# Gathers that add to attributes already in the buffer, and VectorE operands in PSUM, in a four-layer graph network

### What is the reference?

```python
# layer 0: three times
agg = segment_sum(x[src], dst); x = relu(concatenate([x, agg * inv]) @ W + b)
# layer 1: attention, 4 heads of 32
alpha = leaky_relu(a_src[src] + a_dst[dst])
alpha = exp(alpha - segment_max(alpha, dst)[dst]); alpha /= segment_sum(alpha, dst)[dst]
out = segment_sum(xh[src] * alpha[:, :, None], dst)
# layer 2: the edge pass
msg = relu(h[src] + edge_attr); aggr = segment_sum(msg, dst)
# layer 3 needs segment_sum(h[src] + edge_attr, dst)
```

### What does the change do?

In `edge_pass`, SP loads the attributes of a turn twice: into `attr`, as before, and into the message buffers of the next turn. The indirect DMAs write the message buffers, of which there are two sets, with an addition. VectorE's addition and its semaphore are gone; ScalarE waits for the gathers themselves. In all three kinds of pass the comparison window moves from SBUF to PSUM, and in `gat_pass` ScalarE writes the weights (`factors`) a second time, to PSUM, from where the multiplication reads them. In `aggregate` the sums of a half share one PSUM bank, and TensorE and VectorE wait for the whole half.

```diff
 # aggregate
-    NB = 2 * GPH
-    bank_of = lambda h, q, k: net.psum[0:high[k], (h * SG + q) % NB * 512 + k * W:(h * SG + q) % NB * 512 + (k + 1) * W]
+    bank_of = lambda h, q, k: net.psum[0:high[k], h * 512 + (k * SG + q) * W:h * 512 + (k * SG + q + 1) * W]
+    window = net.psum[:, 2 * 512:2 * 512 + W]
...
+                        pe.wait_ge(added, n * 2 * GPH + h * SG + SG)
                         for q in range(SG):
-                            pe.wait_ge(added, n * 2 * GPH + h * SG + q + 1 + 2 * GPH - NB)
...
-                        net.window[:, :].unsqueeze(1).broadcast_to([P, ST, W]),
+                        window.unsqueeze(1).broadcast_to([P, ST, W]),
...
-                        dve.wait_ge(summed[h], n * SG + SG + q + 1)
+                        dve.wait_ge(summed[h], n * SG + 2 * SG)
 # edge_pass
+    window = bank(4)[:, 0:W]
-    gathered = [net.pool_sem() for _ in range(2)]
+    gathered = [[net.pool_sem() for _ in range(2)] for _ in range(2)]
...
-                        pool.wait_ge(message[h], n + 1)
+                        pool.wait_ge(laid[k][h], (r * held[k] + (i - k) // 2) * 32 + 32)
                         pool.sem_inc(moved, 1)
                         for t in range(HALF):
                             pool.indirect_dma_start(
-                                rows[h][:, t * D:(t + 1) * D], None, table,
+                                msgs[k][h][:, t * D:(t + 1) * D], None, table,
                                 bass.IndirectOffsetOnAxis(ap=net.index[:, k, h * HALF + t:h * HALF + t + 1], axis=0)
-                            ).then_inc(gathered[h], 16)
+                                compute_op=ALU.add).then_inc(gathered[k][h], 16)
...
+                def turn(i, n, k):                                  # SP
                     for h in range(2):
                         sp.wait_ge(packed[h], n + 1)
+                        bring(attr[h], i, h, attr_loaded[h])
+                        if not isinstance(i, int) or i < NIT - 1:
+                            bring(msgs[1 - k][h], i + 1, h, laid[1 - k][h])
...
-                        act.wait_ge(message[h], n + 2)
+                        act.wait_ge(gathered[k][h], (r * held[k] + (i - k) // 2) * 256 + 256)
                         S.activation(msgs[k][h], msgs[k][h], ACT.Relu).then_inc(relued[h], 1)
...
+                    if not first:                                   # VectorE
+                        dve.wait_ge(gathered[1 - k][1], (r * held[1 - k] + (i - 2 + k) // 2) * 256 + 256)
                     stage_index(net, i + 1 if first else dve.snap(i + 1), 1 - k).then_inc(index_ready, 1)
                     for h in range(2):
-                        dve.wait_ge(gathered[h], n * 256 + 256)
-                        dve.wait_ge(attr_loaded[h], n * 32 + 32)
-                        V.tensor_tensor(msgs[k][h], rows[h], attr[h], ALU.add).then_inc(message[h], 1)
 # gat_pass
+    factors, window = bank(2)[:, 0:P], bank(3)[:, 0:W4]
...
                     S.activation(ring[s][:, :, D:D + H], u4[:, 0], ACT.Exp)
+                    S.activation(factors, u[:, 0:P], ACT.Exp)
...
-                        V.tensor_tensor(by_head, by_head, x[:, :, D:D + H].unsqueeze(3)
+                        V.tensor_tensor(by_head, by_head, heads4(factors)[:, h * HALF:(h + 1) * HALF].unsqueeze(3)
```

More of the change, by code:

```diff
@@ L62, in __init__ @@
         self.nc, self.ctx, self.dram = nc, ctx, dram
-        self.pool_sems = [ctx.enter_context(nc.semaphore(f"pool_dma{k}")) for k in range(23)]
+        self.pool_sems = [ctx.enter_context(nc.semaphore(f"pool_dma{k}")) for k in range(25)]
         self.stage_sems, self.stage_ctx = [], None
@@ L787, in _ @@
                 nc.vector.memset(Cc[:, 0:REG], 1.0)
-            nc.vector.tensor_copy(net.window[:, :], net.window0[:, :])
+            nc.vector.tensor_copy(window, net.window0[:, :])
             nc.vector.tensor_copy(net.base_now[:, 0:NGRP], net.base[:, 0:NGRP]).then_inc(cleared, 1)
@@ L850, in _ @@
                     stage_index(net, k, k).then_inc(index_ready, 1)
-                nc.vector.tensor_scalar(net.window[:, :], net.window[:, :], float(W), None, ALU.add)
+                nc.vector.tensor_scalar(window, window, float(W), None, ALU.add)
                 nc.vector.tensor_scalar(net.base_now[:, 0:NGRP], net.base_now[:, 0:NGRP], float(W), float(N),
@@ L865, in edge_pass @@
     WIDE = HALF * D
-    rows = [net.work[:, h * HALF * XW:h * HALF * XW + WIDE] for h in range(2)]
     attr = [B[:, (2 + h) * WIDE:(3 + h) * WIDE] for h in range(2)]
@@ L873, in edge_pass @@
     bank = lambda k: net.psum[:, k * 512:(k + 1) * 512]
+    window = bank(4)[:, 0:W]
     sem = lambda k: net.sem(f"ep_{k}")
     two = lambda k: [net.sem(f"ep_{k}{h}") for h in range(2)]
-    gathered = [net.pool_sem() for _ in range(2)]
+    gathered = [[net.pool_sem() for _ in range(2)] for _ in range(2)]
     lists, cleared, index_ready, moved = sem("lists"), sem("cleared"), sem("index"), sem("moved")
-    attr_loaded, message, relued, onehot_ready = two("attr"), two("message"), two("relued"), two("onehot")
+    attr_loaded, relued, onehot_ready = two("attr"), two("relued"), two("onehot")
+    laid = [two("laid_even"), two("laid_odd")]
+    held = [(NIT + 1) // 2, NIT // 2]
     packed, copied, turned, added = two("packed"), two("copied"), two("turned"), two("added")
@@ L903, in gather @@
                             pool.indirect_dma_start(
-                                rows[h][:, t * D:(t + 1) * D], None, table,
-                                bass.IndirectOffsetOnAxis(ap=net.index[:, k, h * HALF + t:h * HALF + t + 1], axis=0)
-                            ).then_inc(gathered[h], 16)
+                                msgs[k][h][:, t * D:(t + 1) * D], None, table,
+                                bass.IndirectOffsetOnAxis(ap=net.index[:, k, h * HALF + t:h * HALF + t + 1], axis=0),
+                                compute_op=ALU.add).then_inc(gathered[k][h], 16)
                 each(pool, r, gather)
@@ L917, in _, with bring @@
                 sp.sem_inc(moved, 1)
-                with sp.Fori(0, NIT) as i:
-                    n = sp.snap(r * NIT + i)
+                def bring(to, i, h, done):
+                    slots = to.rearrange("p (q f) -> p q f", q=GPH)
+                    edge = net.dram["edge_attr_128"]
+                    for q in range(GPH):
+                        if isinstance(i, int) and (i, h, q) == (NIT - 1, 1, GPH - 1):
+                            rest = E - (NGRP - 1) * GE
+                            sp.dma_start(slots[0:rest // GT, q, :], edge[E - rest:E, :].rearrange(
+                                "(p k) f -> p (k f)", k=GT)).then_inc(done, 16)
+                        else:
+                            sp.dma_start(slots[:, q, :], edge[bass.ds((2 * i + h) * HALF * TILE + q * GE, GE), :]
+                                         .rearrange("(p k) f -> p (k f)", p=P)).then_inc(done, 16)
@@ L920, in _ @@
+                def turn(i, n, k):
                     for h in range(2):
                         sp.wait_ge(packed[h], n + 1)
[L922 to L938, removed]
+                        bring(attr[h], i, h, attr_loaded[h])
@@ new lines, in turn @@
+                        if not isinstance(i, int) or i < NIT - 1:
+                            bring(msgs[1 - k][h], i + 1, h, laid[1 - k][h])
+                for h in range(2):
+                    sp.wait_ge(packed[h], r * NIT + 1)
+                    sp.sem_inc(moved, 1)
+                    bring(msgs[0][h], 0, h, laid[0][h])
+                with sp.Fori(0, (NIT - 3) // 2) as j:
+                    for k in range(2):
+                        i = sp.snap(j * 2 + k)
+                        turn(i, sp.snap(r * NIT + i), k)
@@ L940, in _ @@
+                for i in range(NIT - 3, NIT):
+                    turn(i, sp.snap(r * NIT + i), i % 2)
         @block.scalar
@@ L972, in turn @@
                         pe.wait_ge(relued[h], n + 1)
+                        pe.wait_ge(attr_loaded[h], n * 32 + 32)
                         for q in range(GPH):
@@ L989, in _ @@
             for h in range(2):
-                dve.sem_inc(message[h], 1)
                 dve.sem_inc(added[h], 1)
@@ L993, in _ @@
             V.memset(Cc[:, 0:REG], 0.0)
-            for h in range(2):
-                V.memset(attr[h], 0.0)
-            V.tensor_copy(net.window[:, :], net.window0[:, :])
+            V.memset(B[:, 0:6 * WIDE], 0.0)
+            V.tensor_copy(window, net.window0[:, :])
             V.memset(net.src_n[:, NTILE:], 0.0)
@@ L1009, in compare @@
                                     .broadcast_to([P, HALF, W]),
-                                    net.window[:, :].unsqueeze(1).broadcast_to([P, HALF, W]),
+                                    window.unsqueeze(1).broadcast_to([P, HALF, W]),
                                     ALU.is_equal).then_inc(onehot_ready[h], 1)
@@ L1049, in _ @@
                     add(NIT - 1, n, 0, h)
```

(6 more changed lines are left out.)

### What did one profiled run look like?

The page is one execution under the profiler, slowest core; times in us unless marked ns, Lnnn a source line. Parts: engine busy times, 40 slices in busy tenths (PEclk is TensorE's granted clock), DMA queues, the critical chain, the costliest instruction groups (busy, mean ns, idle before and its releaser), DMA issues. The chain is left out here.

```text
span 15406.3 us, 101802 instructions
## 1 busy us (share of the span) xinstructions
PE 6105.3 (40%) x27042; PEld 4786.8 (31%) x27043; DVE 3418.7 (22%) x6131; ACT 998.7 (6%) x1981; POOL 9575.5 (62%) x9490
## 2 busy tenths in 40 slices
PE   3433433333333444444344444563334336233333
PEld 2333333333333233232233333332222223233333
DVE  4222222000001111122233333342111114111111
ACT  1000000000000000000000000040011102000000
POOL 2666666666666666665666666406767771666666
PEclk8555555555555555555555555576667668555555
DMA  3111111111111222222223232222223322222222
GB/s 95 47 49 47 49 47 45 48 48 49 48 49 46 57 58 58 57 59 52 64 65 68 65 69 65 59 88 86 85 85 92 88 83 90 59 53 54 53 56 52
DMA packets 518282, 956.11 MB, mean 62 GB/s; under 512 B 173581, under 2 KB 327634, under 8 KB 516604
## 3 DMA queue, kind: packets, MB, share of 16 engines
q0 software_dynamic: 301056, 623.59, 16.5%
q1 hardware_dynamic: 217120, 331.46, 7.0%
HBM read 846.72 MB, written 107.67 MB: 62 GB/s over the span
## 5 line engine op out<-in xcount | busy, mean ns | idle before, releaser
L739 POOL DMA_INDIRECT work<-rows_a,index x4704 | 4674.3, 994 | 2263.4 <-issue 1527.1
L768 PE MATMUL psum<-onehot,work 128*128 128x80 f32 x12544 | 2696.0, 411 | 4494.6 <-DMA work<-rows_a,index 3137.7
L768 PEld LDWEIGHTS psum<-onehot,work 128*128 128x128 f32 x12544 | 2606.9, 319 | 4600.5 <-issue 4569.4
L1390 POOL DMA_INDIRECT regionC<-attention_rows,index x1568 | 1652.4, 1054 | 978.0 <-issue 463.7
L903 POOL DMA_INDIRECT work<-rows_b,index x1568 | 1641.5, 1047 | 788.3 <-issue 499.8
L739 POOL DMA_INDIRECT work<-rows_b,index x1568 | 1561.0, 996 | 733.1 <-issue 521.2
L826 DVE TENSOR_TENSOR regionA<-regionA,psum 128x80 f32 x784 | 185.2, 236 | 5288.0 <-remote 3219.4
L975 PE MATMUL psum<-regionB,onehot 128*80 128x256 f32 x3136 | 852.5, 439 | 611.5 <-ACT regionB L952 564.1
L975 PEld LDWEIGHTS psum<-regionB,onehot 128*80 128x80 f32 x3136 | 543.2, 177 | 893.8 <-issue 745.4
L182 POOL COPY work<-regionB 128x500 f32 (+1 forms) x75 | 45.5, 606 | 1045.6 <-DVE regionB L648 1045.6
L800 DVE TENSOR_TENSOR onehot<-rel_n,window 128x1280 f32<-128x1280 f32 x392 | 584.6, 1492 | 173.0 <-issue 172.0
(11 more groups left out here) (338 smaller groups left out, 7040.3 us busy)
## 6 DMA issues: line engine op xcount, KB each, us to landing
regionB<-in_edge_attr SPq DMA_DIRECT2D x195, 512.0 KB
work<-rows_a,index POOLq DMA_INDIRECT x4704
work<-rows_b,index POOLq DMA_INDIRECT x3136
work<-edge_columns SPq DMA_DIRECT2D x98, 512.0 KB
regionC<-attention_rows,index POOLq DMA_INDIRECT x1568
x_transposed<-regionA SPq DMA_DIRECT2D x75, 250.0 KB, 6.1
rows_a<-regionC SPq DMA_DIRECT2D x50, 250.0 KB
h_transposed<-regionB SPq DMA_DIRECT2D x50, 250.0 KB, 5.4
```

The costliest lines, as they stand in the source:

```text
L739: pool.indirect_dma_start(rows3[h][:, t, :], None, table, bass.IndirectOffsetOnAxis(ap=net.index[:, k, h * ST + t:h * ST + t + 1], axis=0) ...
L768: last = nc.tensor.matmul(bank_of(h, q, 0), rows3[h][:, t, :], onehot[:, h * ST + t, :], start=(k == 0), stop=(k == GT - 1))
L1390: pool.indirect_dma_start(ring[s][:, t, :], None, net.XH, bass.IndirectOffsetOnAxis(ap=net.index[:, k, t:t + 1], axis=0)).then_inc(gathere ...
```

### How long did it take before?

| | |
|---|---|
| median of 3 runs | 15413.32 us (15406.28 to 15424.25) |
| profiled execution, its own time | 15408.52 us |
| its span | 15406.3 us |
| PE busy | 6105.3 us (40%) |
| VectorE (DVE) busy | 3418.7 us (22%) |
| ScalarE (ACT) busy | 998.7 us (6%) |
| GpSimd (POOL) busy | 9575.5 us (62%) |
| DMA, software queue (the gathers) | 623.59 MB, 16.5% of 16 engines' span |
| DMA, hardware queue | 331.46 MB, 7.0% |

### Did it help?

Slower: a run takes 4.2% more time than it did.

| | before | after |
|---|---|---|
| median of 8 runs | 15409.8 us | 16047.96 us (16035.55 to 16069.07) |
| ratio after to before | | 1.0416, 95% interval 1.0405 to 1.0427 |
| profiled execution: its own time, its span | 15408.52 us, 15406.3 us | 16056.24 us, 16054.4 us |
| GpSimd busy | 9575.5 us | 9925.6 us |
| VectorE busy | 3418.7 us | 3223.9 us |

The kernel is 638 us slower. The page of the kernel after, part 5, has the gathers of the four aggregates (L739, two groups), of the edge pass (L904) and of the attention pass (L1399); they answer to the four rows.

The account below looks back on a forecast made before the run. The prediction took GpSimd's indirect gathers to pace every changed stage. Gains of 240 us in the aggregates, 70 in the attention pass and 330 in the edge pass took 640 from 15413, giving 14770 us, range 14450 to 15150.

Parts of the forecast that it names:

- An adding gather costs about as much as a plain one: Edge pass: 330 of 470 us counted as gain, adding price unshown; range held up to 0.25 us more per gather.
- The forecast's own path to a slower kernel: Edge pass: adding gathers take GpSimd 1.9 us, pass 3450 us, kernel about 16120 us; slower by over 0.2% had chance 0.07.
- Without VectorE's addition the pass comes near 1960 us: Edge pass: without waiting for VectorE's addition, 1568 double-buffered gathers at 1.25 us each take 1960 us instead of 2430.
- the doubled loads hide: Edge pass: the doubled attribute loads run on SP's queue and should hide, adding no time.
- The lengthening of the gathers beside VectorE goes: Aggregates and attention pass: window and weights in PSUM remove gathers' excess over 0.95 us, 279 us and 163 us.
- 240 us of it come through in the aggregates: Four aggregates: of 279 us excess in the gathers, 240 counted as gain, since GpSimd also waits for unnamed releasers.
- The attention pass gains 70 us: Attention pass: of 163 us excess, 70 counted, since other engines close the loop and ScalarE gets one more Exp.

### Why was the prediction wrong?

The forecast was 14770 us, 640 us faster; the kernel is 638 us slower, outside the range of 14450 to 15150. The main cause is the edge pass's adding gather. An indirect DMA that adds costs GpSimd 1.55 us per call; with the addition taken out and nothing else the same call took 0.94 us. With 0.30 us between calls, 1568 calls of 1.55 us are 2901 us, and 91 us of wait at the start make 2992 of the 2998.5 us that the pass took, against 2430 before. With the old edge pass put back into the changed kernel the time was 15482 us, so the edge pass alone costs 566 of the 638 us. Taking out nothing but the addition gave back 413 of these 566 us; the other 153 stay, because GpSimd then waits for attributes instead.

- **An adding gather costs about as much as a plain one.** The forecast counted 330 us of gain in the edge pass and said that nothing showed this price; its range held up to 0.25 us more per call. This is the step that failed: the price is 0.61 us more, 950 us over the pass. The forecast's own path to a slower kernel named the mechanism, with 1.9 us per call and a chance of 0.07; a price that no row showed, multiplied by 1568 calls on the engine that paces the pass, deserved far more. That its 16120 us lie near the measured 16048 is luck: it had the pass 450 us too long and counted 310 us of gain in the other stages, which together lost about 70.
- **Without VectorE's addition the pass comes near 1960 us.** Wrong too, and hidden by the first error. With plain gathers in the new buffers the pass took 2584 us: GpSimd waited 613 us for the attributes to lie in the buffer, where the forecast let the doubled loads hide. So even a free addition would have left this pass slower than the old one with its 2430 us, and that kernel took 15635 us against 15410.
- **The lengthening of the gathers beside VectorE goes.** Right, nearly: the mean fell from 994 and 996 ns to 948 and 946 in the aggregates and from 1054 to 962 in the attention pass, where one VectorE instruction with all operands in SBUF still lengthens 47 calls. The Trainium skill, page "SBUF — State Buffer", section "Who interferes with whom", says that a VectorE instruction with two SBUF inputs contends with a GpSimd instruction that reads SBUF and that one with at most one such input, outside VectorE's two-port modes, does not contend with GpSimd. The trace agrees for the comparison of the aggregates: a gather issued during it took 1.96 us with both inputs in SBUF and 0.94 with one of them in PSUM.
- **240 us of it come through in the aggregates.** 294 us of busy time went, but 227 us came back as idle time before the gathers, and 67 us were left (43 to 46 in five further runs with the same aggregates). The step that failed is to take a shorter busy time on the busiest engine for a shorter loop, although a part of the idle time had no named releaser. With half of the aggregates' matmuls left out the stages took 234 us more, not less, so it is not the amount of TensorE's work that holds GpSimd there. In the code a gather waits there for the sums of the buffer's last rows, and the trace of the kernel after has those sums taken up late: in one wait the half's matmuls are on record until 3492.6 us, VectorE takes up the sums at 3509.38, and the next gather starts at 3509.94, 6.2 us after the one before.

```profile
3485.52 7.11 PE L767 MATMUL psum<-onehot,work 128*128 128x80 f32 x32 [16.09 <-DMA work<-rows_b,index]
...
3509.38 0.24 DVE L825 TENSOR_TENSOR regionA<-regionA,psum 128x80 f32 x1 [35.27 <-remote]
3509.94 0.94 POOL L739 DMA_INDIRECT work<-rows_b,index  x1 [6.22 <-remote]
```

What makes the sums late is open. The change also put the sums of a half into one PSUM bank and made TensorE and VectorE wait for the whole half; that part was never tried alone and may have a share in the lost gain.

- **The attention pass gains 70 us.** It lost 141: the gathers' busy time fell by 144 us and the idle time before them, ended mostly by TensorE's sums, grew by 284. With the weights in SBUF again and no second Exp the pass took 29 to 48 us less, about a third of the loss at most; the rest is not settled.

### What carries over to other kernels?

Before an addition is moved from VectorE into a gather, price one adding call on GpSimd: here it costs 0.61 us more than a plain call, 32 times per turn, to save VectorE two additions of 2.3 us each. Taking a lengthening off the calls of the busiest engine is worth only what the wait that ends last gives back: if the idle time before those calls is ended by another engine, or by one that the profile cannot name, count little of it. And when an expected gain has two conditions (cheap call, no other wait), test each alone, since the first failure hides the second.

### What did the runs show of the hardware?

An adding call's time is GpSimd's own and mostly fixed. With plain and adding calls in alternation each kept its own time (0.99 and 1.55 us), also at the start of the pass, behind 93 us without a gather, and an adding call of 64 rows took 1.42 us. The DMA queue carried 144 packets per adding call and 32 per plain one for the same 64 KB. The Trainium skill, page "DMA: Bandwidth & Descriptors", section "SWDGE vs HWDGE vs iDMA", says that accumulating during a transfer is left to the DMAs that GpSimd issues, whose descriptors it computes in software. No run here tried another issuer; adding cost GpSimd 0.61 us per call.

With plain gathers in an unbroken series, TensorE's sums sometimes came late. In the kernel with plain gathers in the edge pass, the copy that waits for the sums of a half ran 43.8 us after the half's first recorded matmul, and 7.8 us after the end of the last gather before GpSimd's pause; the next half's came 8.5 us after its first matmul (timeline of TensorE, ScalarE, SP's queue and GpSimd):

```profile
11497.25 9.50 PE L985 MATMUL psum<-regionB,onehot 128*80 128x256 f32 x32 [1.20 <-issue]
...
11532.23 0.95 POOL L904 DMA_INDIRECT regionB<-rows_b,index  x1 [0.30 <-issue]
11540.94 1.93 SPq L928 DMA_DIRECT2D regionB<-in_edge_attr  x4
11541.02 0.58 ACT L964 COPY weights<-psum 80x512 f32<-80x512 f32 x1 [44.00 <-remote]
...
11543.66 8.47 PE L985 MATMUL psum<-regionB,onehot 128*80 128x256 f32 x32 [1.21 <-ACT regionB L961]
11549.34 0.94 POOL L904 DMA_INDIRECT regionB<-rows_b,index  x1 [16.16 <-DMA regionB<-in_edge_attr]
11552.17 0.58 ACT L964 COPY weights<-psum 80x512 f32<-80x512 f32 x1 [8.76 <-PE psum L985]
```

With adding gathers the longest wait of that copy was 10.5 us over the whole pass. In the kernel before, whose gathers are plain too, it was 64.3 us, so the lateness did not come with the change (waits over the pass, before and after):

```profile
ACT weights L955 <- remote: 1158.6, 32, 64.3
...
ACT weights L965 <- PE psum L986: 944.6, 98, 10.5
```

In the pass with plain gathers the late sums delay the laying of the next attributes and so lengthen GpSimd's wait: SP issues the loads at 11540.94, with the late sums, and the waiting gather starts at 11549.34. Halving the matmuls took only 138 us off that pass, so it is not their number alone. What makes TensorE late was not tried; the records of its matmuls end long before their sums are taken up.
